# The copies of v, the early key sums and one place in the turn of PSUM banks

### Which function is being tuned?

```python
q, k, v = heads(xn @ Wq), heads(xn @ Wk), heads(xn @ Wv)      # xn = layernorm(x)
q, k = relu(q) + 0.001, relu(k) + 0.001
context = cumsum(k outer v)                                   # causal, along the rows
attn = q . context / (q . cumsum(k))
x = x + attn @ Wo + bo
x = x + fp4(silu(fp4(x2n) @ fp4(w_gate).T) * (fp4(x2n) @ fp4(w_up).T)) @ fp4(w_down).T   # x2n = layernorm(x)
```

### Which lines change?

The order of the four turns in the sequence's third chunk (c = 2) gets one empty place ahead of its late key banks; a place that the turn left empty further on, between the second and the third bank of `av` in that chunk, falls away by the rule that keeps pairs of banks side by side. The banks of that chunk from `late_kv` to the second `av` bank are thereby one number higher, and all others are the same. On TensorE the early keys by values (`keys_by_values`) of the chunks c = 1 and 2 come between the two passes of probs times v, instead of ahead of both; for c = 0 they stay ahead. On ScalarE the copies of v come ahead of the square of x. On VectorE the early key sum comes ahead of the end of x's rounding.

```diff
@@ turn of banks
         for c in range(CHUNKS):
             odd, update = c % 2 == 1, c < CHUNKS - 1
-            keys += [("late_kv", c, n) for n in range(2) if c]
+            keys += [("none", "c", c)] * (c == 2) + [("late_kv", c, n) for n in range(2) if c]
@@ TensorE, attend
-                pe.wait_ge(k_ready, 2 * ((CHUNKS - 1) * b + c + 1))
-                kv = [banks.take(pe, ("kv", c, n), b, state_mid_ready, lambda b: (CHUNKS - 1) * b + c + 1)
-                      for n in range(2)]
-                keys_by_values(c, kv, False).then_inc(kv_early_done, 1)
+                def early_keys():
+                    pe.wait_ge(k_ready, 2 * ((CHUNKS - 1) * b + c + 1))
+                    kv = [banks.take(pe, ("kv", c, n), b, state_mid_ready, lambda b: (CHUNKS - 1) * b + c + 1)
+                          for n in range(2)]
+                    keys_by_values(c, kv, False).then_inc(kv_early_done, 1)
+
+                if c == 0:
+                    early_keys()
...
                 for first in (True, False):
+                    if c and not first:
+                        early_keys()
                     for half in range(2):
@@ ScalarE, step
+                if now and following:
+                    evacuate_v(c, u + 1, c % 2, 1 - c // 2)
                 if normed:
                     act.wait_ge(x_scaled_ready, g)
                     act.activation(x_square[:], x_scaled[:], ACT.Square, scale=SQUARE_SCALE
                                    ).then_inc(x_square_ready, 1)
-                if now and following:
-                    evacuate_v(c, u + 1, c % 2, 1 - c // 2)
@@ VectorE, step
-                if normed:
-                    end_x()
                 if last:
                     residual()
                 if now and c < CHUNKS - 1:
                     add_early()
+                if normed:
+                    end_x()
```

### What does the profiler show before the change?

How to read it: one execution, slowest core, us unless ns; L and a number is a source line. 1 busy time by engine, 2 the same in 40 slices (tenths; PEclk the granted TensorE clock), 3 DMA queues, 4 the chain that set the end, 5 groups by cost and what they waited for, 6 DMA issues and landing times.

```text
span 1668.2 us, 55386 instructions
## 1 busy us (share of the span) xinstructions
PE 1586.3 (95%) x24484; PEld 1497.5 (90%) x24484; DVE 1130.3 (68%) x2439; ACT 669.1 (40%) x1272; POOL 455.9 (27%) x631
## 2 busy tenths in 40 slices
PE   7799999999999999999999999999999999999976
PEld 6789899999989989999989999999999999999975
DVE  8777666667666667666667666667666667666665
ACT  5344344343443434444333443434344343444322
POOL 3322232223222222232222222222232323233201
PEclk9999999999999999999999999999999999999988
DMA  4100000000000000000000000000000000000000
GB/s 141 43 3 15 15 5 15 12 15 15 14 6 14 12 15 15 15 5 15 12 15 15 14 6 14 12 15 15 15 5 15 11 15 15 15 5 15 9 8 10
DMA packets 22013, 26.82 MB, mean 16 GB/s; under 512 B 1808, under 2 KB 20752, under 8 KB 21776
## 3 DMA queue, kind: packets, MB, share of 16 engines
q1 hardware_dynamic: 21776, 23.27, 4.4%
HBM read 14.88 MB, written 8.39 MB: 14 GB/s over the span
## 4 chain that ended last, share of the span: by engine, by line
PE 79%; DVE 11%; ACT 4%; issue 3%; POOL 1%; DMA 1%; POOLq 0%; SPq 0%; DVEq 0%
PE bank L421 60%; PE bank L651 3%; PE bank L691 3%; PE bank L595 3%; PE bank L563 2%; PE bank L532 2%; DVE probs L1289 1%; DVE xT_lo L1149 1%; ACT xn L956 1%; ACT xT_hi L812 1%; PE bank L621 1%; POOL rstd L1095 1%; PE bank L641 1%; PE bank L483 1%; PE bank L521 1%
## 5 line engine op out<-in xcount | busy, mean ns | idle before, releaser
L1076 POOL TENSOR_SCALAR qkT<-qkT 128x512 f32<-128x512 f32 x256 | 190.8, 750 | 290.6 <-ACT qkT L806 290.6
L806 ACT ACTIVATE qkT<-bank 128x512 f32<-128x512 f32 x256 | 152.9, 598 | 269.2 <-PE bank L421 269.1
L421 PE MATMUL bank<-xT_hi,wqk_hi 128*128 128x256 f32 x1024 | 212.0, 288 | 2.0 <-issue 1.4
L421 PE MATMUL bank<-xT_hi,wqk_lo 128*128 128x256 f32 x1024 | 203.4, 280 | 0.0
L421 PE MATMUL bank<-xT_lo,wqk_hi 128*128 128x256 f32 x1024 | 203.4, 280 | 0.0
L1095 POOL TENSOR_TENSOR rstd<-var,minus_half 128x1 f32<-128x1 f32 x64 | 35.0, 547 | 506.8 <-DVE var L1353 506.8
L421 PEld LDWEIGHTS bank<-xT_hi,wqk_hi 128*128 128x128 f32 x1024 | 155.6, 189 | 4.5 <-issue 1.5
L421 PEld LDWEIGHTS bank<-xT_lo,wqk_hi 128*128 128x128 f32 x1024 | 156.2, 188 | 0.0
L421 PEld LDWEIGHTS bank<-xT_hi,wqk_lo 128*128 128x128 f32 x1024 | 156.0, 188 | 0.0
L1149 DVE TENSOR_TENSOR hqT_lo<-bank,hqT_hi 128x512 fp32r<-128x512 f32 (+1 forms) x128 | 68.0, 553 | 122.2 <-ACT hqT_hi L930 119.6
L1149 DVE TENSOR_TENSOR attnT_lo<-bank,attnT_hi 128x512 fp32r<-128x512 f32 x128 | 88.3, 691 | 67.2 <-ACT attnT_hi L924 67.2
(11 more groups left out here) (171 smaller groups left out, 3911.5 us busy)
## 6 DMA issues: line engine op xcount, KB each, us to landing
x_in<-in_L_attn_x SPq DMA_DIRECT2D x32, 256.0 KB, 2.7
out<-out_sb SPq DMA_DIRECT2D x64, 128.0 KB, 1.7
qkT<-in_L_attn_Wq SPq DMA_DIRECT2D x1, 1024.0 KB, 8.2
qkT<-in_L_attn_Wk SPq DMA_DIRECT2D x1, 1024.0 KB, 10.3
probs<-in_L_attn_Wv SPq DMA_DIRECT2D x1, 512.0 KB, 3.6
k_tok<-in_L_attn_Wv SPq DMA_DIRECT2D x1, 512.0 KB, 6.1
attn<-in_L_attn_Wo SPq DMA_DIRECT2D x1, 512.0 KB, 11.6
x<-in_L_attn_Wo SPq DMA_DIRECT2D x1, 512.0 KB, 12.3
```

Source lines behind the costliest of these rows:

```text
L421: at = pe.matmul(dst, lhs_at(kt), rhs_at(kt), start=first and kt == 0, stop=last and kt == k_tiles - 1)
L806: act.activation(flat(qkT[:, 2 * m:2 * m + 2, :]), bank[bank_of["qk", c, n]][:], ACT.Relu).then_inc(qk_relu, 1)
L1076: pool.tensor_scalar(at, at, QK_EPS, 1.0, ALU.add, ALU.mult).then_inc(qk_ready, 1)
```

### How long did it take before?

| | |
|---|---|
| time, median of 3 runs | 1672.59 us (1671.9 to 1672.92) |
| the profiled execution, its own time | 1669.97 us |
| the profiled execution, its span | 1668.2 us |
| mean granted TensorE clock, share of full | 0.992 |
| PE (TensorE matmul) busy | 1586.3 us, 95% |
| PEld (TensorE weight load) busy | 1497.5 us, 90% |
| DVE (VectorE) busy | 1130.3 us, 68% |
| ACT (ScalarE) busy | 669.1 us, 40% |
| POOL (GpSimd) busy | 455.9 us, 27% |
| chain that ended last | PE 79%, DVE 11%, ACT 4%, issue 3% |

### What happened to the run time?

New time over old: 0.9826, so faster.

The changed kernel took 1642.57 us (median of 4 runs, 1642.19 to 1644.54) where the kernel before took 1672.24 us (median of 4). The ratio is 0.9826, with a 95% interval of 0.9809 to 0.9843: 29.7 us less. The span of the profiled execution went from 1668.2 to 1641.1 us, at a granted clock of 0.991 of full, so at the higher of the two levels as before (0.992).

A forecast was written before the change was run, and what follows sets the result against it. The prediction took TensorE to bound the kernel, so only its idle time could be won: 1672.6 - 15 - 19 + 2, about 1641 us. It predicted 1640 us, between 1633 and 1651, with chance 0.95 for faster.

The forecast's parts named there:

- TensorE bounds the kernel, and only its idle time can be won: Whole kernel: TensorE bounds it, so only its own idle time can be won; no work is added.
- First chunk, 15 us, by taking the early sum ahead of the rounding: In 16 first chunks weight loads idle 0.94 us while the early key sum waits behind x's rounding; frees about 15 us.
- Third chunk, 19 us, by the bank's place in the turn: In 15 third chunks probs times v idles 1.25 us for a bank of v; one place further frees up to 19 us.
- the earlier copy of v as an extra: Third chunk: v is also copied earlier on ScalarE, counted within the same gain of up to 19 us.
- The later early keys cost 2 us, as a tight fit of the early sum: Early keys run 0.56 us later in two chunks; the sum just fits, waiting 0 to 0.2 us in some: 2 us off.
- the rounding of x alone, whose consumer comes a step later: On VectorE the rounding of x ends under a microsecond later, and its consumer comes a step later; no cost counted.
- the sum came out at 1641 us: Whole kernel: 1672.6 - 15 - 19 + 2, about 1641 us.
- 2.6 us in the second chunks, which it named but did not count: Second chunks: the time would be a little less if they gain too; no size given.
- The other side, the rounding behind the early sum delaying the normalizing of attention until TensorE's transposes wait, 40 us: Rival: transposes wait 0.85 us in 47 or more chunks, 40 us against 34 won, 1679 us; chance of slower 0.02.

### Why was the prediction right, and where its reasons were not?

The main cause of the 29.7 us is that TensorE, busy for 95% of the span, no longer stands idle in two places of each sequence. In the first chunk it had waited 0.94 us for the early key sum, which VectorE made only after two rounding passes of x; in the third chunk 1.25 us for a PSUM bank out of which ScalarE was still copying v. Both are 0 in the changed kernel's trace: 0.94 x 16 + 1.25 x 15 = 34 us, and 0.16 x 16 = 2.6 us more in the second chunk. Against that, the wait for the rounded hidden rows `hq`, which falls in the second chunk, grew from 6.6 to 15.3 us, by 8.7 us. The sum, 36.4 - 8.7 = 28 us, is close to the 27.1 us by which the profiled spans differ (1668.2 and 1641.1 us). Idle time is a rough measure of a wait, since running loads can cover part of one: each of the waits that went was about 0.08 us longer than its idle time (3 us in all), and a new one of 0.12 us in 26 chunks (3 us) shows as no idle time. The two roughly cancel.

- **TensorE bounds the kernel, and only its idle time can be won: right.** Its busy time changed by 3.8 us of 1586.
- **First chunk, 15 us, by taking the early sum ahead of the rounding: right.** With this order alone the kernel took 1655.57 us, 16 us less, and its trace shows the first chunk's wait gone while the third chunk's stood at 17.2 us as before.
- **Third chunk, 19 us, by the bank's place in the turn: the size was right, the cause was mis-assigned.** The prediction named the empty place first and the earlier copy of v as an extra. Without the place, and with the early keys ahead of both passes, the kernel took 1634.41 us, and with the place 1634.33 us: the place wins nothing beside the earlier copy. With only the place taken out of the change the kernel took 1648.40 us, 6 us more, but there too no wait for v came back; what grew was pauses of TensorE that no semaphore ends. The place or the earlier copy, either one, takes the wait for v away. But neither wins the whole 1.25 us by itself, since the early sum behind the rounding then ends last: with the place alone 0.61 us of idle time stayed in the third chunk (1659.44 us), and with the earlier copies alone too (1664.60 us). The three effects do not add up part by part; the new order on VectorE is what makes the third chunk's gain whole, and the prediction did not say that its 19 us hang on it.
- **The later early keys cost 2 us, as a tight fit of the early sum: this wait came, and a larger one beside it was left out.** The forecast was 0 to 0.2 us in some chunks. The loads start 0.12 us later than when the sum is ready in time (0.59 against 0.47 us after the loads of `state`), in 26 of the second and third chunks, which makes 3 us. The prediction followed the early keys to the sum and stopped there, and for the new order on VectorE it took the rounding of x alone, whose consumer comes a step later. Behind the sum on VectorE come the rounding of x and, in the second chunk, that of the hidden rows, which GpSimd then scales to `hq`, and `hq` had only 0.25 us to spare. With the early keys put back ahead of both passes the kernel took 1634.33 us, 8 us less. Of this 4.4 us is the wait for `hq` (10.9 us in place of 15.3) and 3 us the one for the early sum. The placement amid the passes thus was a loss, and the rest of the change wins 38 us.
- **That the sum came out at 1641 us is in part luck.** It left out 8.7 us of waiting for `hq`. It also left out gains that made up for much of that: 2.6 us in the second chunks, which it named but did not count, and about 3 us by which the waits were longer than their idle time.
- **The other side, the rounding behind the early sum delaying the normalizing of attention until TensorE's transposes wait, 40 us: it did not come true,** as these transposes show no wait. The mechanism, a later rounding that makes TensorE wait, did, by way of `hq`.

Counted from the second chunk's first product with v, `hq` begins 4.84 us later in the changed kernel, and 4.02 us later in the one before. Of these 0.82 us, 0.46 go back with the early keys. Most of the other 0.36 us is one VectorE pass over the hidden rows that takes 1.20 us instead of 0.89 us while GpSimd's product `xq`, itself 1.21 us instead of 0.62 us, runs at the same time. In the old order the early sum stood between the rounding of x and that of the hidden rows, and the product ran mostly beside the sum.

### What carries over to other kernels?

When two waits of a bottleneck engine end one behind the other, fixing the first shows only what lies between them: with one of two interlocked causes gone, 0.61 of 1.25 us stayed. Price what you delay by the next users on the same queue, to the first one that the bottleneck needs, and not only by its direct consumer; here the slack that counted, 0.25 us, was three operations further on. And take a change of several parts apart even if it wins: one part of this one won nothing and one lost 8 us.

### What did the runs show of the hardware?

VectorE and GpSimd slow each other down. In the second chunk of the changed kernel a GpSimd product of two inputs of 128x256 took 1.21 us, as it began (749.92) just after a VectorE pass with two inputs had begun (749.77 to 750.65), and the next VectorE pass took 1.20 us instead of 0.89 us. It is so throughout that trace: the 30 products that ran beside such passes over the hidden rows took 1.2 us, and the other 34 took 0.6 us, 33 of them beside VectorE operations that take an input from PSUM. The Trainium skill says in "SBUF — State Buffer", section "SBUF: two separate sides", that the port pair which the two share is an exclusive lock: of a VectorE operation with two SBUF inputs and a GpSimd operation that reads SBUF, whoever comes second fully blocks. The trace agrees in its shape: the product ends at 751.13, 0.48 us after the first pass, as if it had done most of its work only then, and the next pass ends at 751.88, 0.75 us after the product. That one waits for the other's whole instruction was not tested by a run.

TensorE pauses for up to 1.8 us where no semaphore is waited for, mostly amid its densest runs, those of 64x65 matmuls. The pauses of over 0.25 us between 150 and 1600 us add up to between 2.9 and 12.5 us in the kernels here, and gave a kernel whose waits are otherwise the same 6 us in the time. The eight traces have 46 such pauses in all, and before each of them a packet of the instruction queue ends 1.2 to 1.6 us before TensorE resumes. A trace has only 178 to 180 such packets in these 1450 us, so by chance a pause would have one so placed about one time in twenty. The pauses are thus waits for instructions. The Trainium skill describes in "Runtime: NRT & Kernel Launch", section "Instruction fetch mechanics", that instructions arrive in blocks of 16 KiB, and holds that crossing a block is mostly hidden. The traces agree with both: the queue's 196 packets carry 3.21 MB, 16 KB each, and only 4 to 11 of some 179 were followed by such a pause. What decides how many pauses a program has stays open, and a difference of a few microseconds between two kernels should be looked for there as well as in the waits.
